# The second small layer by Strassen's scheme, seven products in place of eight

### What is the reference?

```python
B, N, D, O = (1024, 2048, 512, 512)
sum_emb = sae_features @ emb
sum_sq = sae_features * sae_features @ (emb * emb)
interaction = 0.5 * (sum_emb * sum_emb - sum_sq)
h = jax.nn.relu(interaction @ mlp1_w.T + mlp1_b)
interaction_out = h @ mlp2_w.T + mlp2_b          # the second small layer
linear_out = sae_features @ linear_w.T + linear_b
return linear_out + interaction_out
```

### Which lines change?

The second small layer becomes seven products LA to LG. Four of them take sums of hidden blocks (`sum_n2`, on VectorE), four take sums of weight blocks (`v_raw`), which ScalarE begins by copies and GpSimd's queue finishes by four adding transfers, the last after two others. The banks of LA, LG, LC and LE are added to `lin` by VectorE while the layer runs (`begin_y`), those of LB, LF and LD at its end (`result`). The split of the second layer's weights (`w2_hi`, `w2_lo`) moves from the end of stage M into stage Q. In stage Q the banks of QE and QC are copied out by ScalarE and added to `s` by two adding transfers instead of by VectorE, and the load of the second layer's weights waits for both. Buffers are placed anew, and semaphores are added; those lines are left out here.

```diff
--- before.py
+++ after.py
@@ -54,7 +54,17 @@
 H_ORDER = (4, 5, 2, 3, 6, 7, 0, 1)
-Y_BANK = {4: 4, 5: 5, 6: 6, 7: 7, 0: 2, 1: 3, 2: 0, 3: 1}
+LA, LG, LC, LE, LB, LF, LD = range(7)
+L_BANK = {LA: 6, LG: 4, LC: 2, LE: 6, LB: 0, LF: 6, LD: 2}
+L_FRESH = (LA, LG, LC, LB)
+L_LAST = 4
 def build(nc, xT, emb, linT, w1T, w2T, bias, outT):
...
@@ -66,7 +76,7 @@
     BANKS = DT * H
     NH = D // 2
     assert BANKS == 8 and H == 2 and KT == 16 and DT == 4
-    RESULTS = [(j, 0, NB) for j in (4, 5, 6, 7, 0, 1, 2)] + [(3, 0, NB // 2), (3, NB // 2, NB)]
+    RESULTS = [(j, 0, NB) for j in (0, 1, 4, 6, 5, 7, 2)] + [(3, 0, NB // 2), (3, NB // 2, NB)]
     WARM_UPS = 7
     KB = 1024
...
@@ -269,7 +303,7 @@
                 j = {MA: 6, MB: 4, MG: 0}[i]
                 return s[:, j:j + 2, :]
             k = 2 * {MC: 0, ME: 1, MF: 2, MD: 3}[i]
-            return n_sum[:, k:k + 2, :]
+            return n_sum[k // 4][:, k % 4:k % 4 + 2, :]
         def f_half(f, h):
             return f[:, 4 * h:4 * h + 4, :]
...
@@ -366,6 +400,9 @@
             for j in range(STEPS):
                 sp.wait_ge(z4_summed[j], 16)
             sp.dma_start(w1_raw[:], w1T.rearrange("t p n -> p t n")).then_inc(w1_loaded, 16)
+            sp.wait_ge(qe_summed, 16)
+            sp.wait_ge(qc_summed, 16)
             sp.dma_start(w2_raw[:], w2T.rearrange("t p n -> p t n")).then_inc(w2_loaded, 16)
             for n, (j, c0, c1) in enumerate(RESULTS):
@@ -423,6 +460,26 @@
             sum_z4(2)
             sum_z4(3)
             sum_t4(1)
+            gp.wait_ge(q_copied, 2)
+            gp.wait_ge(s_squared, 2)
+            gp.dma_start(s[:, 2:4, :], q_part[:, 0:2, :], accum_op=ALU.add).then_inc(qe_summed, 16)
+            gp.wait_ge(q_copied, 4)
+            gp.wait_ge(s_squared, 3)
+            gp.dma_start(s[:, 6:8, :], q_part[:, 2:4, :], accum_op=ALU.add).then_inc(qc_summed, 16)
+            v11, v22 = w2_raw[:, 2:4, 0:NH], w2_raw[:, 0:2, NH:]
+            gp.wait_ge(v_begun, 1)
+            gp.dma_start(v_raw[:, 0:2, :], v11, accum_op=ALU.add).then_inc(v_summed[0], 16)
+            gp.wait_ge(v_begun, 3)
+            gp.dma_start(v_raw[:, 4:6, :], v22, accum_op=ALU.add).then_inc(v_summed[2], 16)
+            gp.wait_ge(v_summed[0], 16)
+            gp.dma_start(v_raw[:, 2:4, :], v_raw[:, 0:2, :], accum_op=ALU.add).then_inc(v_summed[1], 16)
+            gp.wait_ge(v_begun, 4)
+            gp.wait_ge(v_summed[1], 16)
+            gp.dma_start(v_raw[:, 6:8, :], v_raw[:, 2:4, :], accum_op=ALU.add).then_inc(v_summed[3], 16)
         @block.tensor
         def _(pe):
@@ -518,9 +575,12 @@
                     if j == 0 and i < 2:
                         pe.wait_ge(dve_evicted, dves(PD) - DT + 2 * i + d + 1)
                     elif j == 0:
-                        if i in (QE, QF, QD):
-                            pe.wait_ge(q_read, {QE: 0, QF: 2, QD: 4}[i] + d + 1)
+                        if i == QE:
+                            pe.wait_ge(q_read, d + 1)
+                        elif i in (QF, QD):
+                            pe.wait_ge(q_copied, {QF: 0, QD: 2}[i] + d + 1)
                         else:
                             pe.wait_ge(u_ready, {QC: 0, QG: 2}[i] + d + 1)
@@ -565,59 +625,67 @@
                     mm.then_inc(m_done if d == 1 else m_bank_summed, 1)
-            def layer2(h, o, t, w, m, bank, c0, c1, start=False, stop=False):
-                return nc.tensor.matmul(psum[:, bank, c0:c1], w[:, t, o * P:(o + 1) * P],
-                                        m[h][:, t, c0:c1], start=start, stop=stop, skip_group_check=True)
-            def early(h, o, t, w, m, start=False):
-                j = h * DT + o
-                return layer2(h, o, t, w, m, Y_BANK[j], 0, NB // 2 if j == RESULTS[-1][0] else NB, start)
-            for h, t0 in ((1, 0), (0, 2)):
-                first = 2 * (1 - h)
-                pe.wait_ge(w2_hi_ready, 1)
-                pe.wait_ge(hid_hi_ready, first + 2)
-                if h == 1:
+            def last_halves(i):
+                for half in range(2):
+                    c0, c1 = half * NH, (half + 1) * NH
+                    if i == LC and half == 1:
+                        pe.wait_ge(y_begun, 3)
+                    for t in range(2):
+                        wt, wd = (t, 3) if i == LD else (t, 1)
+                        hi, lo = (w2_hi, w2_lo) if i == LD else (v_hi, v_lo)
+                        for n, (a, b) in enumerate(((hi, l_hi[i]), (hi, l_lo[i]), (lo, l_hi[i]))):
+                            mm = nc.tensor.matmul(psum[:, L_LAST if half else L_BANK[i] + 1, c0:c1],
+                                                  a[:, wt, wd * P:(wd + 1) * P], b[:, t, c0:c1],
+                                                  start=i == LC and t == 0 and n == 0, stop=t == 1 and n == 2,
+                                                  skip_group_check=True)
+                    mm.then_inc(l_done if half else l_part_summed, 1)
+            pe.wait_ge(w2_hi_ready, 1)
+            pe.wait_ge(w2_lo_ready, 1)
+            for i in range(7):
+                if i in (LA, LG, LB):
+                    pe.wait_ge(hid_hi_ready, {LG: 2, LA: 4, LB: 6}[i])
+                    pe.wait_ge(hid_lo_ready, {LG: 1, LA: 2, LB: 3}[i])
+                else:
+                    pe.wait_ge(l_hi_ready, {LC: 1, LE: 2, LF: 3, LD: 4}[i])
+                    pe.wait_ge(l_lo_ready, {LC: 1, LE: 2, LF: 3, LD: 4}[i])
+                if i in (LG, LC):
+                    pe.wait_ge(v_hi_ready, 1 if i == LG else 2)
+                    pe.wait_ge(v_lo_ready, 1 if i == LG else 2)
+                if i == LA:
+                    pe.wait_ge(z_done, 2)
+                if i == LG:
                     pe.wait_ge(u_ready, 8)
-                    pe.wait_ge(z_done, 2)
-                else:
+                if i == LC:
                     pe.wait_ge(z_done, 6)
-                for o in range(DT):
-                    if h == 0 and o == 2:
-                        pe.wait_ge(hid_ready, 8)
-                        pe.wait_ge(hid_hi_ready, 8)
-                    for t in (t0, t0 + 1):
-                        early(h, o, t, w2_hi, h_hi, t == t0)
-                pe.wait_ge(hid_lo_ready, first + 2)
-                for o in range(DT):
-                    for t in (t0, t0 + 1):
-                        early(h, o, t, w2_hi, h_lo)
-                pe.wait_ge(w2_lo_ready, 1)
-                for o in range(DT):
-                    for t in (t0, t0 + 1):
-                        early(h, o, t, w2_lo, h_hi)
-            for j, c0, c1 in RESULTS:
-                h, o = divmod(j, DT)
-                if o == 0:
-                    pe.wait_ge(hid_hi_ready, 6 if h else 8)
-                    pe.wait_ge(hid_lo_ready, 6 if h else 8)
-                tiles = (2, 3) if h else (0, 1)
-                bank = Y_BANK[j]
-                if c0 > 0:
-                    tiles, bank = (2, 3, 0, 1), Y_BANK[RESULTS[0][0]]
-                    pe.wait_ge(y_ready, 1)
-                for t in tiles:
-                    layer2(h, o, t, w2_hi, h_hi, bank, c0, c1, start=c0 > 0 and t == tiles[0])
-                    layer2(h, o, t, w2_hi, h_lo, bank, c0, c1)
-                    mm = layer2(h, o, t, w2_lo, h_hi, bank, c0, c1, stop=t == tiles[-1])
-                mm.then_inc(mlp2_summed, 1)
+                if i == LB:
+                    pe.wait_ge(hid_ready, 8)
+                    pe.wait_ge(hid_hi_ready, 6)
+                if i == LD:
+                    pe.wait_ge(y_begun, 7)
+                for d in range(2):
+                    if i == LE:
+                        pe.wait_ge(y_begun, d + 1)
+                    if i == LF:
+                        pe.wait_ge(y_begun, 7 + d + 1)
+                    if d == 1 and i in (LC, LD):
+                        last_halves(i)
+                        continue
+                    for t in range(2):
+                        if i in (LA, LB, LD):
+                            wt, wd = (2 if i == LA else 0) + t, d + (2 if i == LD else 0)
+                            w_hi, w_lo = w2_hi, w2_lo
+                        else:
+                            wt, wd = 2 * {LC: 0, LE: 1, LF: 2, LG: 3}[i] + t, d
+                            w_hi, w_lo = v_hi, v_lo
+                        mm = three(L_BANK[i] + d, w_hi, w_lo, wt, wd, l_hi[i], l_lo[i], t,
+                                   start=i in L_FRESH and t == 0, stop=t == 1, skip=True)
+                    mm.then_inc(l_done if d == 1 else l_bank_summed, 1)
         @block.scalar
         def _(eng):
@@ -721,11 +789,34 @@
             def hidden(n, source):
                 j = H_ORDER[n]
-                h, o = divmod(j, DT)
+                o = j % DT
+                if n // 2 != 2:
+                    i = {0: LG, 1: LA, 3: LB}[n // 2]
+                    nc.scalar.activation(l_hi[i][:, n % 2, :], source, ACT.Relu, bias=b_sb[:, 1, o:o + 1], scale=0.5
+                                         ).then_inc(hid_hi_ready, 1)
```

(211 more changed lines are left out.)

### What did one profiled run look like?

How to read it: one execution, slowest core, us unless ns; L and a number is a source line. 1 busy time by engine, 2 the same in 40 slices (tenths; PEclk the granted TensorE clock), 3 DMA queues, 4 the chain that set the end, 5 groups by cost and what they waited for, 6 DMA issues and landing times.

```text
span 277.4 us, 3244 instructions
## 1 busy us (share of the span) xinstructions
PE 273.4 (99%) x1205; PEld 223.9 (81%) x1205; DVE 211.9 (76%) x214; ACT 161.5 (58%) x180; POOL 16.0 (6%) x22
## 2 busy tenths in 40 slices
PE   8999999999999999999999999999999999999995
PEld 3888888888888888888888888888888888888885
DVE  3865378999977686994960699989979999789253
ACT  2556532554454447757975997596496553789100
POOL 0000000000000000000123314600000000000000
PEclk9999999999999999999999999999999999999999
DMA  6999989724244898679799999999500000000034
GB/s 195 375 368 374 363 298 285 245 76 150 81 151 152 249 288 284 209 192 364 206 247 255 211 211 184 192 203 206 216 1 0 2 0 0 2 0 0 0 141 164
DMA packets 35535, 49.50 MB, mean 178 GB/s; under 512 B 2368, under 2 KB 25152, under 8 KB 35520
## 3 DMA queue, kind: packets, MB, share of 16 engines
q1 hardware_dynamic: 32496, 39.34, 43.2%
q0 software_dynamic: 2592, 9.44, 17.8%
q10 hardware_dynamic: 432, 0.52, 0.7%
HBM read 37.75 MB, written 2.10 MB: 144 GB/s over the span
## 4 chain that ended last, share of the span: by engine, by line
PE 99%; DVE 0%; issue 0%
PE psum L430 90%; PE psum L569 8%; PE psum L440 1%; DVE lin L1140 0%; DVE zeros L1011 0%
## 5 line engine op out<-in xcount | busy, mean ns | idle before, releaser
L430 PE MATMUL psum<-mov_hi,sta_hi 128*128 128x512 f32 x222 | 85.0, 389 | 0.0
L430 PE MATMUL psum<-mov_hi,sta_lo 128*128 128x512 f32 x222 | 84.9, 389 | 0.0
L430 PE MATMUL psum<-mov_lo,sta_hi 128*128 128x512 f32 x222 | 84.9, 389 | 0.0
L430 PEld LDWEIGHTS psum<-mov_hi,sta_hi 128*128 128x128 f32 x222 | 41.6, 188 | 9.4 <-issue 0.7
L430 PEld LDWEIGHTS psum<-mov_lo,sta_hi 128*128 128x128 f32 x222 | 41.6, 188 | 8.8
L430 PEld LDWEIGHTS psum<-mov_hi,sta_lo 128*128 128x128 f32 x222 | 41.6, 188 | 8.6 <-DVE sta_lo L1024 0.2
L430 PE MATMUL psum<-qm_hi,qs_hi 128*128 128x512 f32 x112 | 43.6, 389 | 0.0
L430 PE MATMUL psum<-qm_lo,qs_hi 128*128 128x512 f32 x112 | 43.6, 389 | 0.0
L430 PE MATMUL psum<-qm_hi,qs_lo 128*128 128x512 f32 x112 | 43.6, 389 | 0.0
L635 ACT CAST sta_hi<-w_raw 128x1024 fp32r<-128x1024 f32 x18 | 19.0, 1055 | 30.9 <-PE psum L430 22.9
L907 DVE TENSOR_TENSOR sta_lo<-w_raw,sta_hi 128x1024 fp32r<-128x1024 f32 x18 | 22.0, 1224 | 16.1 <-ACT sta_hi L635 16.1
(11 more groups left out here) (96 smaller groups left out, 346.2 us busy)
## 6 DMA issues: line engine op xcount, KB each, us to landing
x<-xT SPq DMA_DIRECT2D x22, 512.0 KB, 7.4
w_raw<-emb SPq DMA_DIRECT2D x34, 256.0 KB, 4.3
w_raw<-linT SPq DMA_DIRECT2D x34, 256.0 KB, 5.2
f<-emb SPq DMA_DIRECT2D x8, 512.0 KB, 7.8
x<-x POOLq DMA_DIRECT2D x8, 512.0 KB, 9.0
sig<-x POOLq DMA_DIRECT2D x4, 512.0 KB, 9.2
x<-sig POOLq DMA_DIRECT2D x4, 512.0 KB, 7.1
outT<-lin SPq DMA_DIRECT2D x7, 256.0 KB, 2.1
```

Source lines behind the costliest of these rows:

```text
L430: return nc.tensor.matmul(psum[:, bank, :], sta[:, st, d * P:(d + 1) * P], mov[:, mt, :], start=start, stop=stop, skip_group_check=skip)
```

### How fast was the old version?

| | us |
|---|---|
| median of 3 runs | 279.91 |
| lowest, highest | 279.72, 280.08 |
| the profiled execution, its own time | 279.17 |
| the profiled execution, its span in the trace | 277.4 |
| TensorE busy | 273.4 (99%) |
| VectorE busy | 211.9 (76%) |
| ScalarE busy | 161.5 (58%) |
| GpSimd busy | 16.0 (6%) |

### What was expected?

TensorE bounded the end before; after the change VectorE's long in-order queue was to set it, with TensorE waiting. 279.9 + 4.2 (later end) + 1.0 (stage Q) gave about 285.1 us, range 282.0 to 288.5.

### Faster or slower?

New time over old: 1.0259, so slower.

| | before | after |
|---|---|---|
| median, us | 279.82 | 287.13 |
| lowest to highest, us (4 runs each) | 279.66 to 280.08 | 286.84 to 287.49 |
| the profiled execution, its own time and its span, us | 279.17, 277.4 | 287.13, 285.3 |

The changed kernel takes 1.0259 times as long (95% interval 1.0246 to 1.0272), 7.31 us more. The profiled execution before was 0.65 us under its median, so spans (7.9 us apart) overstate the difference by about that much.

A forecast was written before the change was run, and what follows sets the result against it.

The forecast's parts named there:

- TensorE's saving: Second small layer: 12 of its 96 products of 512 columns go away, about 2.8 us less of TensorE.
- VectorE's queue: From 247.70 on: thirteen operations 14.7 us, four additions 2.6, sixteen banks about 11; 28.4 us, ending at 276.1 without a pause.
- The 3.4 us of idle time: VectorE before the first sums' rests: 3.4 us idle, as ScalarE's hidden tiles come at two activations each, weight splits between.
- TensorE's waits: Second small layer: TensorE waits about 2.4 us for LA's hidden rests, about 3 within LC for the bank LG's addition frees.
- Stage Q: VectorE, already busy there, also gets the weights' rest of 2.29 us, behind a later load: 1 us of TensorE stall.
- the sum that moves the end by 4.2 us: End of the second layer: VectorE's queue, its idle and TensorE's waits move the end to about 279.5, 4.2 later.
- The strongest way to the other side: ScalarE runs ahead, VectorE's queue closes up, TensorE keeps its 2.8 us: near 278.5; chance of faster 0.07.

### Why was the prediction right about the direction and 2.1 us short?

The forecast was 285.1 us, slower by 5.2; measured were 287.13, slower by 7.31, within the range given.

**Main cause.** VectorE's added work for the second layer: three rests (lo parts) of hidden tiles, two of weights, four sums and four rests of sums, thirteen operations of 1024 elements, 1.13 us each from start to start. With all thirteen cut to a few elements, and TensorE's and ScalarE's work kept, the kernel took 280.66 us: 6.47 of the 7.31 us were gone, with most of the waits and the slow clock that came with them. With only four of the thirteen cut short it took 283.33.

**How much is the queue and how much the clock.** Kernels at full clock part the two. With matmuls on zeros put into TensorE's two waits the clock stayed full and the kernel took 284.89, 2.24 us less than 287.13: that is the clock. With the thirteen operations cut short, the seven executions at full clock had a median of 280.42, 4.47 less again: that is the queue in VectorE. The last 0.60, down to the 279.82 of the kernel before, is what the rest of the change costs in sum.

**TensorE's saving: right.** Twelve of 96 products less were put at 2.8 us. At full clock and without the waits the layer's matmuls take 19.3 us in the trace, where the layer took 22.0.

**VectorE's queue: right in size.** It was put at 28.4 us of work, from the addition that ends LA's hidden block to the last one. The trace after has 33.1 us there (249.91 to 283.04), 4.8 of them idle, so 28.3. The 3.4 us of idle time put ahead of the first rests of sums came out as 3.1; the other 1.7 is VectorE waiting for TensorE's last banks, which the sum left out. With the waits filled and the clock full, this 1.7 shrinks to 0.3.

The Trainium skill, page "VectorE: DVE Perf Modes", section "Mode 2×_2P — use both read ports for one tensor", says that an fp32 `tensor_tensor` stays at the basic rate, one result per cycle; at the 0.96 GHz in that page's specifications 1024 elements are an estimated 1.07 us. The trace agrees, with 1.13 from start to start.

**TensorE's waits: right in place, and in size by offsetting errors.** 2.4 us were forecast before the first product and about 3 within the third (LC); measured were 3.1 and 2.1. One is 0.7 over and the other 0.9 under, so their sum is near by luck.

**Stage Q: right within the measurement.** Forecast 1 us; with stage Q's part alone put into the kernel before, 0.81. In the traces before and after, stage Q grew by 1.2 us.

**The step that failed: the sum that moves the end by 4.2 us.** It let VectorE's queue set the end, and had every matmul after a wait at full speed. In the trace TensorE's granted clock is 0.50 at 260 to 262 and at 270 to 272, after it had stood still for 3.1 and 2.1 us, and its matmuls start 0.43 us apart in place of 0.227: 3.4 us in all. The Trainium skill, page "TensorE: Matmul & The Clock Gate", section "Part 1: The HAM clock gate", says that the clock has two levels and that an idle engine falls to the lower one. The trace agrees on the levels, with 1.00 before the waits and 0.50 after them.

With the two waits filled by matmuls on zeros the kernel took 284.89 us, so by the medians the clock costs 2.24 of its 3.4 us. The rest lies behind VectorE: the second half of LC's last bank began at 269.06 at full clock and at 269.04 with the slow clock. Take the 2.24 away, and the forecast of 285.1 is 0.2 us off. The traces say the same of the step itself: from the layer's beginning to the end of the last addition it is 22.7 us before (252.44 to 275.09) and 26.9 with the waits filled (254.63 to 281.48), 4.2 more, and with the slow clock 28.5 (254.58 to 283.04).

**The strongest way to the other side** (VectorE's queue closing up, 278.5) did not come. Even with the thirteen operations cut short the kernel took 280.66, 0.84 more than the kernel before (0.60 at full clock). TensorE still waits 1.75 us for ScalarE's hidden tiles there, so that its part of the layer takes 21.8 us, 0.3 less than before, and stage Q's 0.8 us is more than that.

Why the clock fell in one execution and not in another stays open: with four operations cut short the profiled execution kept the full clock after a wait of 2.95 us, where the changed kernel's fell after 2.92.

### What carries over to other kernels?

A scheme that saves products pays in sums, splits and bank additions, so count those on the engine that has to make them, in its program order and only over the stretch where they fall: here 12 matmuls of 0.227 us were saved for thirteen operations of 1.13 us, most of which could not begin before ScalarE's hidden tiles were there. VectorE's share of the whole span (76%) says nothing of that; its room was before the layer and in its middle, while the new work had to run where the results also come out. When the forecast has TensorE standing still for two or three microseconds, allow for some of the matmuls behind the wait at half clock (here 3.4 us lost in the execution after), and then ask which of them are hidden behind the engine it waited for (here all but 2.24).

### What did the runs show that was not expected?

- The first slow clock came a little after the wait, not in it: TensorE began again at 257.66 at full clock (starts 0.23 us apart) and slowed at about 258.9, until about 262.3.
- After much the same wait (2.92 us, 2.95) one execution lost the clock and one did not. Nor does less of the slow clock always mean less time: of the changed kernel's four executions three had a mean clock of 0.988 and one 0.994, and that one took the longest, 287.49.
- An earlier last addition need not end the kernel earlier: with the last bank in one piece it ended 1.5 us earlier, and the last store still landed at 285.0, because it took 3.4 us in place of 1.9.
- The four adding transfers of 256 KB between on-chip buffers that the weight sums need landed in 3.3 to 4.5 us each. The last of them was there at 249.16, and ScalarE began to split the sums at 252.50, so ScalarE did not wait for them.
